# Edge attention of a four-layer graph network: running maxima in two copies, their updates spread over two items, masks made one item earlier

## The chip, the cores and the metric

The kernel runs on one core of one Trainium2 chip. The metric is the device time of one execution in microseconds. Three runs of the kernel before took 4137.4, 4148.22 and 4151.08 us; their median, 4148.22 us, is the time before.

## What is computed

Four graph layers run over 3125 nodes with 256 features and 50000 edges sorted by destination, with a layer normalisation behind each. The change touches the third layer alone, a graph transformer with 4 heads of 64 features:

```python
aw_q_edge = q_att[etype, col_idx]
msg_edge = v_msg[etype, row_idx]
attn_score = jnp.sum(aw_q_edge * k[row_idx], axis=-1)
score = attn_score * (relation_pri[etype] / SQRT_DK)
m = jax.ops.segment_max(score, col_idx, num_segments=n)
ex = jnp.exp(score - m[col_idx])
denom = jax.ops.segment_sum(ex, col_idx, num_segments=n)
agg = jax.ops.segment_sum(alpha[..., None] * msg_edge, col_idx, num_segments=n)
```

The kernel does this as an online softmax: it goes over the edges once, keeps a running maximum per node and head, and rescales what was already summed where the maximum of a node grows.

## The kernel before, in words

`attention_edges` (from L1543) works through 220 items. An item is a pair of tiles of 128 edges each, against one window of 128 destination nodes; 28 batches of up to B = 8 items follow one another, the last one of 4. All engines run one loop over `i`, written out in full; each stage of an item's work stands at a fixed number of iterations behind the item's start (the constants at L1553 to L1562), and semaphores order the engines among each other. A stage of the vector engine (DVE) whose input comes from the same engine waits on a semaphore too.

What an item `k` passes through, in order:

- **Gather.** The GpSimd queue (L1654) gathers the key and value rows of a pair of tiles into `kv`, a ring of 22 pairs, once SyncE has told it that an old pair was summed (L1628 to L1630).
- **Mask.** DVE compares the destination rows with the row number (`masks`, L1840, instruction L1844): the one-hot matrix that spreads node rows over edges, in a ring of 20. The destination rows come by DMA, issued by ScalarE six items ahead (`spread_rows`, L728).
- **Spread q.** TensorE (PE) multiplies the mask with the query rows (`spread_q`, L1670).
- **Scores.** DVE multiplies keys and queries (`multiply`, L1853) and, after a wait on that product, reduces over each head (L1860).
- **Maxima inside a batch.** ScalarE makes a second one-hot matrix, edge by node (`distance` and `one_hot`, L1775 and L1783, `APART` and `HOT` iterations behind, a ring of 16 that the sum in `sum_rows` frees). DVE and PE find each run's largest score by a transpose, a scan and a transpose back (`starts`, `running`, `turn_near`, `turn_scores`, `turn_tops`), PE spreads it to the nodes (`spread_best`, L1703, three groups of at most three items), and DVE makes one candidate per item (`candidates`, L1902 to L1912, the table `found_at`).
- **Running maxima.** `maxima(b)` (L1915) stands in one iteration, `maxed_at`, that is item start + 16. It first waits until PE has read the old maxima for every item of the batch before (`max_spread`, L1919), keeps a copy of the batch's first window in `old` (L1924), updates the window of each of the 8 items (L1930, each after a wait on the one before and followed by a load of the next window's number into a register, L659), and subtracts (L1938) to get how far the first window's maximum grew; ScalarE takes the exponential (`rescale`, L1788).
- **Weights.** PE spreads the maxima over the edges (`spread_max`, L1725, item + 17); DVE subtracts them (`differences`, L1953, item + 18); ScalarE takes the exponential and weighs half of the values (`weigh`, L1796 and L1803); DVE weighs the other half (`weigh`, L1960, item + 19).
- **Sum.** PE sums the weighted rows by node (`sum_rows`, L1713, item + 20) and DVE adds them to the accumulator (`add`, L1980, item + 21; with a rescale first, L1975 and L1977, at the first item of a batch).

So two orders matter. On PE each iteration runs `spread_q(i)`, then the batch's small jobs, then `sum_rows(i - 20)`, then `spread_max(i - 17)` (L1730 to L1744). On DVE each iteration runs this, L1985 to L2006:

```python
masks(i)
repeat(...); starts(...); running(...); candidates(...)
load_open(...); maxima(maxed_at[i])
differences(i - DIFF)
add(i - ADD)
weigh(i - WEIGH)
multiply(i - 1)
```

`multiply` there is the product and the reduction of one item. Instructions of an engine run in program order, so whatever waits in this list holds up all that stands behind it.

Of the kernel before, what the change touches and what calls it, by code (L numbers as in the profile page):

```python
# [25 lines left out]
ALU = mybir.AluOpType  # L26
# [3 lines left out]
P = 128  # L30
# [3 lines left out]
HEADS = 4  # L34
# [22 lines left out]
WINDOWS = NT + 1  # L57
# [1485 lines left out]
def attention_edges(nc, m):  # L1543
# [10 lines left out]
    near_at = {items[0] + 4: b for b, items in enumerate(batches)}  # L1554
    turn_at = {items[0] + B + 1: b for b, items in enumerate(batches)}
    back_at = {items[0] + B + 3: b for b, items in enumerate(batches)}
    best_at = {items[0] + B + 4 + k: (b, items[3 * k:3 * k + 3]) for b, items in enumerate(batches) for k in range(3)}
    found_at = {items[0] + 2 * B - 1: b for b, items in enumerate(batches)}
    maxed_at = {items[0] + 2 * B: b for b, items in enumerate(batches)}
    APART, HOT = 5, 6  # L1560
    SPREAD_BACK, DIFF, WEIGH, SUM, ADD = 17, 18, 19, 20, 21
    total = ITEMS + ADD + 1  # L1562

    with ExitStack() as ctx:
# [18 lines left out]
        scores = sb("scores", [P, 4, B, 2 * HEADS])  # L1583
        diff = sb("diff", [P, 2, 2 * HEADS])
        vx = sb("vx", [P, 3, 2, ACCW])
        old = sb("old", [P, 2, HEADS])
        moved = sb("moved", [P, 2, HEADS])
        factor = sb("factor", [P, 2, HEADS])
        (arrived, released, blank, spread_ready, q_spread, multiplied, scored, repeated, near_turned, near_copied,
# [69 lines left out]
        @block.tensor  # L1659
        def _(pe):  # L1660
            regs = ItemRegisters(pe, m, "edge_q", I_WIN, I_WIN + 1)
            late = ItemRegisters(pe, m, "edge_mx", I_WIN, I_WIN + 1)
            pe.wait_ge(m.q_back, 16)

            def spread_q(i):
                pe.wait_ge(spread_ready, i + 1)
                if i >= 3:
                    pe.wait_ge(multiplied, i - 2)
                for j in (0, 1):
                    mm = pe.matmul(bank(m, SPREAD[i % 3], j * D, (j + 1) * D), mask(i)[:, j * P:(j + 1) * P],  # L1670
                                   window(m.acc, regs.win(i) + 1, 0, D), start=True, stop=True)
                mm.then_inc(q_spread, 1)
                regs.load(i + 1)

            def turn_near(b):
                n = 2 * HEADS * len(batches[b])
                pe.wait_ge(repeated, b + 1)
                if b >= 1:
                    pe.wait_ge(run_ready, b)
                pe.transpose(m.ps[0:n, TURN, 0:P], near_rep[:, b % 2, 0:n], m.ident[:, :]).then_inc(near_turned, 1)  # L1680

            def turn_scores(b):
                n = 2 * HEADS * len(batches[b])
                pe.wait_ge(scored, batches[b][-1] + 1)
                pe.wait_ge(near_copied, b + 1)
                pe.transpose(m.ps[0:n, TURN, 0:P], scores[:, b % 4, 0:len(batches[b]), :].rearrange("p i f -> p (i f)"),
                             m.ident[:, :]).then_inc(score_turned, 1)

            def turn_tops(b):
                n = 2 * HEADS * len(batches[b])  # L1690
                pe.wait_ge(top_ready, b + 1)
                if b >= 1:
                    pe.wait_ge(best_ready, 2 * b)
                pe.transpose(bank(m, BACK, 0, n), tops[0:n, b % 2, :], m.ident[0:n, 0:n]).then_inc(top_turned, 1)

            def spread_best(b, items):
                pe.wait_ge(topx_ready, b + 2)
                for k in items:
                    pe.wait_ge(onehot_ready, k + 1)
                    for j in (0, 1):  # L1700
                        c = 2 * (k % B) + j
                        o = BEST + c * (HEADS + 1)
                        mm = pe.matmul(bank(m, BACK, o, o + HEADS + 1), onehot(k)[:, j * P:(j + 1) * P],  # L1703
                                       topx[:, b % 2, c, :], start=True, stop=True)
                    mm.then_inc(best_spread, 1)

            def sum_rows(k):
                pe.wait_ge(by_dve, k + 1)
                pe.wait_ge(by_act, k + 1)
                if k >= 3:  # L1710
                    pe.wait_ge(added, k - 2)
                for j in (0, 1):
                    mm = pe.matmul(bank(m, MIXED[k % 3], 0, ACCW), onehot(k)[:, j * P:(j + 1) * P], vx[:, k % 3, j, :],  # L1713
                                   start=(j == 0), stop=(j == 1))
                mm.then_inc(summed, 1)

            def spread_max(k):
                pe.wait_ge(maxed, batches[k // B][-1] + 1)
                if k >= 3:
                    pe.wait_ge(diff_ready, k - 2)  # L1720
                if k >= 6:
                    pe.wait_ge(added, k - 5)
                for j in (0, 1):
                    o = AT + j * HEADS
                    mm = pe.matmul(bank(m, MIXED[k % 3], o, o + HEADS), mask(k)[:, j * P:(j + 1) * P],  # L1725
                                   window(m.mx, late.win(k)), start=True, stop=True)
                mm.then_inc(max_spread, 1)
                late.load(k + 1)

            for i in range(total):  # L1730
                if i < ITEMS:
                    spread_q(i)
                if i in near_at:
                    turn_near(near_at[i])
                if i in turn_at:
                    turn_scores(turn_at[i])
                if i in back_at:
                    turn_tops(back_at[i])
                if i in best_at:
                    spread_best(*best_at[i])  # L1740
                if 0 <= i - SUM < ITEMS:
                    sum_rows(i - SUM)
                if 0 <= i - SPREAD_BACK < ITEMS:
                    spread_max(i - SPREAD_BACK)  # L1744
            regs.free()
            late.free()
# [79 lines left out]
        def _(dve):  # L1826
# [20 lines left out]
            def multiply(i):  # L1847
                dve.wait_ge(q_spread, i + 1)
                dve.wait_ge(arrived, regs.need(i))
                if i >= 2:  # L1850
# [3 lines left out]
                                        bank(m, SPREAD[i % 3], 0, 2 * D).rearrange("p (j d) -> p j d", j=2),  # L1854
                                        ALU.mult).then_inc(multiplied, 1)
                regs.load(i + 1)
                dve.wait_ge(multiplied, i + 1)
                if i >= 4 * B:
                    dve.wait_ge(diff_ready, (i // B - 3) * B)
# [52 lines left out]
                nc.vector.tensor_tensor(best2[:, b % 2, 0:len(items), :], two[:, :, 0, :], two[:, :, 1, :],  # L1912
                                        ALU.max).then_inc(best_ready, 1)

            def maxima(b):  # L1915
                items = batches[b]
                dve.wait_ge(best_ready, 2 * b + 2)
                if b >= 1:
                    dve.wait_ge(max_spread, items[0])  # L1919
                    dve.wait_ge(maxed, items[0])  # L1920
                    first = window(m.mx, wins.win(items[0]))
                    if b >= 2:
                        dve.wait_ge(shifted, b - 1)
                    nc.vector.tensor_copy(old[:, b % 2, :], first).then_inc(kept, 1)  # L1924
                    dve.wait_ge(kept, b)
                for k in items:
                    mx = window(m.mx, wins.win(k))
                    if k >= 1:
                        dve.wait_ge(maxed, k)
                    nc.vector.tensor_tensor(mx, mx, best2[:, b % 2, k % B, :], ALU.max).then_inc(maxed, 1)  # L1930
                    wins.load(k + 1)
                    if k == items[0] and b >= 1:
                        home = window(m.mx, into_first(b))
                if b >= 1:
                    dve.wait_ge(maxed, items[-1] + 1)
                    if b >= 3:
                        dve.wait_ge(factored, b - 2)
                    nc.vector.tensor_tensor(moved[:, b % 2, :], old[:, b % 2, :], home, ALU.subtract).then_inc(shifted, 1)  # L1938

            opened = [dve.alloc_register(f"edge_open{k}") for k in (0, 1)]  # L1940

# [1 line left out]
                if 1 <= b < len(batches):  # L1943
                    dve.load([opened[b % 2]], m.items[0:1, batches[b][0], I_WIN:I_WIN + 1])

            def into_first(b):
                return dve.snap(opened[b % 2], min_val=0, max_val=NT)

            def differences(k):
# [32 lines left out]
                into.load(k + 1)  # L1982

            load_open(1)
            for i in range(total):  # L1985
                if i < ITEMS:
                    masks(i)
                if i in repeat_at:
                    repeat(repeat_at[i])
                if i - 2 in near_at:  # L1990
                    starts(near_at[i - 2])
                if i - 1 in turn_at:
                    running(turn_at[i - 1])
                if i in found_at:
                    candidates(found_at[i])
                if i in maxed_at:
                    load_open(maxed_at[i] + 1)
                    maxima(maxed_at[i])
                if 0 <= i - DIFF < ITEMS:
                    differences(i - DIFF)  # L2000
                if 0 <= i - ADD < ITEMS:
                    add(i - ADD)
                if 0 <= i - WEIGH < ITEMS:
                    weigh(i - WEIGH)
                if 1 <= i <= ITEMS:
                    multiply(i - 1)  # L2006
            for r in opened:
                dve.free_register(r)
            regs.free()
# [565 lines left out]
def four_graph_layers(nc, a, out):  # L2575
    with ExitStack() as ctx:
# [72 lines left out]
        m.rstd = sb("rstd", [P, NT])  # L2649
        m.zero = sb("zero", [P, 1])  # L2650
        m.dis = sb("dis", [P, NT])
        m.mx = sb("mx", [P, WINDOWS, HEADS])
        m.bias = sb("bias", [P, 3, D])
        m.skip = sb("skip", [P, NTYPES])

# [63 lines left out]
```

## Time and profile before

| what | value |
|---|---|
| median of three runs | 4148.22 us (4137.4 to 4151.08) |
| the profiled execution's own time | 4139.09 us |
| its span, from the first to the last instruction | 4137.3 us |
| mean granted clock of TensorE, as a share of full speed | 0.862 |
| first and last product of the edge loop (L1853), us from the span's start | 2519.2 and 3536.8 |
| busy over the whole span: PE, DVE, ACT, POOL | 71%, 50%, 33%, 33% |

The span lies 1.8 us below the execution's own time. The edge loop is about a quarter of it. A row of the timeline gives an instruction's start, its length, its engine, its line and in brackets the idle time of that engine before it with what ended it; "issue" means that no event of another instruction ended it.
### The profile page before, as it was taken

The numbers are of one execution on the slowest core, as the hardware profiler recorded it, in microseconds if no ns is written. First come the engines' busy times: TensorE is split into PE (matmuls) and PEld (weight loads), VectorE is DVE, ScalarE is ACT, GpSimd is POOL, SyncE is SP. The second block draws the span as 40 slices with busy tenths as digits, with TensorE's granted clock in tenths as the row PEclk, the third lists the DMA queues.
The fourth block names the chain that finished last, engine by engine and source line by source line (L and its number), as shares of the span: only waits on it lengthen the run. The fifth ranks groups of instructions, "written<-read, shape, count | busy, mean of one in ns | idle before, by whom it ended". The sixth has DMA issues, their size and how long they took to land. (4 is left out here: it accounts for less than half of the span.)

```text
span 4137.3 us, 52206 instructions
## 1 busy us (share of the span) xinstructions
PE 2919.9 (71%) x11271; PEld 1849.7 (45%) x11271; DVE 2054.2 (50%) x5656; ACT 1377.7 (33%) x3675; POOL 1358.5 (33%) x1290
## 2 busy tenths in 40 slices
PE   3993222946666666659996993676676667699999
PEld 1441001423333233336554442565565556548787
DVE  9992200034555555545554443666666666481123
ACT  1320000311222122226884551554445444331211
POOL 2887775034444444420001224333333333000000
PEclk9996666967988888889998995888888887699999
DMA  4430000322333333313445775444444444117465
GB/s 138 154 144 29 23 29 28 156 100 85 104 109 103 105 102 107 100 48 89 128 133 156 317 309 192 125 133 122 127 129 127 125 126 122 50 37 236 152 230 171
DMA packets 215996, 517.18 MB, mean 125 GB/s; under 512 B 50756, under 2 KB 81894, under 8 KB 212006
## 3 DMA queue, kind: packets, MB, share of 16 engines
q0 software_dynamic: 69936, 221.12, 17.1%
q1 hardware_dynamic: 115058, 222.81, 16.2%
q10 hardware_dynamic: 30724, 70.03, 4.7%
q8 instruction: 114, 1.87, 0.2%
q14 instruction: 164, 1.34, 0.1%
HBM read 333.34 MB, written 180.49 MB: 124 GB/s over the span
## 5 line engine op out<-in xcount | busy, mean ns | idle before, releaser
L383 PE MATMUL ps<-w,xt 128*128 128x512 f32 x1000 | 481.4, 642 | 304.4 <-issue 212.4
L1654 POOL DMA_INDIRECT edge_kv<-table,rows_i x391 | 370.7, 948 | 659.2 <-SPq L1630 583.2
L1670 PE MATMUL ps<-acc,x 128*128 x880 | 294.0, 464 | 373.9 <-DVE x L1844 317.4
L331 POOL DMA_INDIRECT records<-rec,slots x391 | 482.6, 1234 | 202.6 <-issue 125.2
L695 POOL DMA_INDIRECT rel_g<-table,rows_i x391 | 389.7, 997 | 471.6 <-SPq L707 378.5
L383 PEld LDWEIGHTS ps<-w,xt 128*128 128x128 f32 x1000 | 203.3, 207 | 565.1 <-issue 469.7
L1173 PE MATMUL ps<-cells_wide,cells_near 128*128 128x448 bf16 x980 | 309.7, 410 | 173.3 <-issue 88.8
L1014 PE MATMUL ps<-rel_g,rel_onehot 128*128 x880 | 299.0, 472 | 144.6 <-issue 89.1
L1670 PEld LDWEIGHTS ps<-acc,x 128*128 128x128 f32 x880 | 176.9, 223 | 410.2 <-issue 391.8
L359 ACT ACTIVATE tb<-ps 128x1024 f32<-128x1024 f32 x125 | 127.7, 1023 | 635.7 <-PE ps L383 250.0
L1207 ACT ACTIVATE q<-ps 128x896 f32<-128x896 f32 x100 | 91.7, 917 | 678.7 <-PE ps L1173 572.4
L1306 PE MATMUL ps<-gcn_parts,gcn_cells 128*128 128x512 f32 x1250 | 305.9, 401 | 12.5 <-DVE gcn_parts L1530 8.0
L1046 DVE TENSOR_TENSOR acc<-acc,ps 128x256 f32 x220 | 92.7, 422 | 416.8 <-PE ps L1014 380.8
L1014 PEld LDWEIGHTS ps<-rel_g,rel_onehot 128*128 128x128 f32 x880 | 177.0, 223 | 252.3 <-issue 233.8
L1173 PEld LDWEIGHTS ps<-cells_wide,cells_near 128*128 128x128 bf16 x980 | 100.4, 102 | 384.3 <-issue 360.6
L1306 PEld LDWEIGHTS ps<-gcn_parts,gcn_cells 128*128 128x128 f32 x1250 | 237.3, 190 | 64.1 <-issue 8.8
L1306 PE MATMUL ps<-conv_parts,conv_cells 128*128 128x512 f32 x625 | 243.9, 452 | 4.2 <-DMA conv_cells<-cells 4.2
L1803 ACT ACTIVATE edge_vx<-edge_kv,edge_vx 128x64 f32 x880 | 234.8, 337 | 33.1 <-ACT edge_vx L1796 1.0
L1271 DVE TENSOR_SCALAR cells_wide<-cells_ids,q 128x896 bf16<-128x896 f16 x490 | 209.9, 464 | 4.4 <-remote 2.1
L1713 PE MATMUL ps<-edge_vx,edge_hots 128*128 128x261 f32 x600 | 196.2, 457 | 12.1 <-DVE edge_vx L1960 12.0
L1796 ACT ACTIVATE edge_vx<-edge_diff 128x8 f32<-128x8 f32 x220 | 46.3, 210 | 470.1 <-DVE edge_diff L1953 427.9
L1853 DVE TENSOR_TENSOR edge_prod<-edge_kv,ps 128x512 f32<-128x512 f32 x220 | 151.2, 687 | 84.5 <-issue 62.1
(395 smaller groups left out, 5057.5 us busy)
## 6 DMA issues: line engine op xcount, KB each, us to landing
gcn_cells<-cells SPq DMA_DIRECT2D x250, 320.0 KB, 3.6
table<-tb SPq DMA_DIRECT2D x125, 512.0 KB
conv_cells<-cells SPq DMA_DIRECT2D x125, 320.0 KB, 3.0
cells<-q ACTq DMA_DIRECT2D x75, 448.0 KB
edge_dst_bc<-dst_rows ACTq DMA_DIRECT2D x110, 256.0 KB
cells<-q ACTq DMA_DIRECT2D x25, 256.0 KB
records<-rec,slots POOLq DMA_INDIRECT x391
rel_g<-table,rows_i POOLq DMA_INDIRECT x391
```

The source lines that it names most:

```text
L331: pool.indirect_dma_start(out=m.records, out_offset=bass.IndirectOffsetOnAxis(ap=slots[:, j:j + 1], axis=0), in_=rec[:, j, :], in_offset=N ...
L383: mm = pe.matmul(bank(m, b + h, 0, 512), xt[:, t % 2, k, :], w20[:, k, c:c + 512], start=(k == 0), stop=(k == 1))
L695: pool.indirect_dma_start(out=m.g[:, 2 * slot_of(p) + j, 0:D], out_offset=None, in_=table, in_offset=bass.IndirectOffsetOnAxis(ap=m.rows_i ...
L1014: mm = pe.matmul(bank(m, i % BANKS, 0, D), m.onehot[:, 2 * k + j, :], window(m.g, slot + j, 0, D), start=(j == 0), stop=(j == 1))
L1173: mm = pe.matmul(out, self.near[:, i // self.BATCH % 2, i % self.BATCH, :], self.wide[:, i % self.HOTS, k * HALF:(k + 1) * HALF], start=Fa ...
L1271: nc.vector.tensor_scalar(self.wide[:, i % self.HOTS, :], self.ids[:, :], self.code_of[:, i:i + 1], None, ALU.is_equal).then_inc(self.wide ...
L1306: mm = pe.matmul(bank(self.m, banks[w % len(banks)], 0, 2 * D), self.a[:, k, at * P:(at + 1) * P], self.m.parts[:, g, :], start=(g == 0), ...
L1654: pool.indirect_dma_start(out=kv[:, p % R, j, :], out_offset=None, in_=m.table8[0:ROWS * RELS8, :], in_offset=bass.IndirectOffsetOnAxis(ap ...
L1670: mm = pe.matmul(bank(m, SPREAD[i % 3], j * D, (j + 1) * D), mask(i)[:, j * P:(j + 1) * P], window(m.acc, regs.win(i) + 1, 0, D), start=Tr ...
L1713: mm = pe.matmul(bank(m, MIXED[k % 3], 0, ACCW), onehot(k)[:, j * P:(j + 1) * P], vx[:, k % 3, j, :], start=(j == 0), stop=(j == 1))
L1803: ins = nc.scalar.activation(vx[:, k % 3, j, h * DK:(h + 1) * DK], rows, ACT.Copy, scale=vx[:, k % 3, j, D + h:D + h + 1])
L1853: nc.vector.tensor_tensor(prod[:, i % 2, :, :], part, bank(m, SPREAD[i % 3], 0, 2 * D).rearrange("p (j d) -> p j d", j=2), ALU.mult).then_ ...
```

## The change

`mx` becomes two copies, one for batches of even number and one for odd ones. A batch carries its first window over from the other copy by one small copy and updates its own copy; the separate buffer `old` goes. `maxima` is cut into ten steps (the copy, eight updates, the subtraction), five in each of two iterations, items start + 15 and + 16, each placed behind another operation of DVE. The wait on `max_spread` becomes one for the batch before the last. `masks` is made for item `i + 1` in iteration `i`, and stands between the product and the reduction, which are parted into `multiply` and `reduce`; the product moves to the front of the iteration. `spread_best` runs in two groups of four, the candidates are taken one iteration earlier, and ScalarE makes its one-hot matrices one iteration earlier.

```diff
-    best_at = {items[0] + B + 4 + k: (b, items[3 * k:3 * k + 3]) for b, items in enumerate(batches) for k in range(3)}
-    found_at = {items[0] + 2 * B - 1: b for b, items in enumerate(batches)}
+    best_at = {items[0] + B + 4 + k: (b, items[4 * k:4 * k + 4]) for b, items in enumerate(batches) for k in range(2)}
+    found_at = {items[0] + 2 * B - 2: b for b, items in enumerate(batches)}
-    APART, HOT = 5, 6
+    APART, HOT = 4, 5
...
-                                   window(m.mx, late.win(k)), start=True, stop=True)
+                                   window(m.mx[:, k // B % 2, :, :], late.win(k)), start=True, stop=True)
...
                 regs.load(i + 1)
+
+            def reduce(i):
                 dve.wait_ge(multiplied, i + 1)
...
-            def maxima(b):
-                items = batches[b]
-                dve.wait_ge(best_ready, 2 * b + 2)
-                if b >= 1:
-                    dve.wait_ge(max_spread, items[0])
+            def maxima(i, part):
+                b, turn = divmod(i - (2 * B - 1), B)
+                if turn > 1 or not 0 <= b < len(batches):
+                    return
+                items, step = batches[b], 5 * turn + part
+                here, there = m.mx[:, b % 2, :, :], m.mx[:, (b + 1) % 2, :, :]
+                if step == 0 and b >= 1:
                     dve.wait_ge(maxed, items[0])
-                    first = window(m.mx, wins.win(items[0]))
                     if b >= 2:
-                        dve.wait_ge(shifted, b - 1)
-                    nc.vector.tensor_copy(old[:, b % 2, :], first).then_inc(kept, 1)
-                    dve.wait_ge(kept, b)
-                for k in items:
-                    mx = window(m.mx, wins.win(k))
+                        dve.wait_ge(max_spread, batches[b - 2][-1] + 1)
+                    nc.vector.tensor_copy(window(here, first_window(b)), window(there, first_window(b))).then_inc(kept, 1)
+                if 1 <= step <= len(items):
+                    k = items[step - 1]
+                    mx = window(here, wins.win(k))
...
                     if k >= 1:
                         dve.wait_ge(maxed, k)
                     nc.vector.tensor_tensor(mx, mx, best2[:, b % 2, k % B, :], ALU.max).then_inc(maxed, 1)
                     wins.load(k + 1)
...
+                if step == 9:
+                    if b >= 1:
+                        dve.wait_ge(maxed, items[-1] + 1)
...
             load_open(1)
+            masks(0)
             for i in range(total):
-                if i < ITEMS:
-                    masks(i)
+                if 1 <= i <= ITEMS:
+                    multiply(i - 1)
...
-                if i in maxed_at:
-                    load_open(maxed_at[i] + 1)
-                    maxima(maxed_at[i])
+                if i + 1 < ITEMS:
+                    masks(i + 1)
+                maxima(i, 0)
+                if 1 <= i <= ITEMS:
+                    reduce(i - 1)
+                maxima(i, 1)
                 if 0 <= i - DIFF < ITEMS:
                     differences(i - DIFF)
+                maxima(i, 2)
                 if 0 <= i - ADD < ITEMS:
                     add(i - ADD)
+                maxima(i, 3)
                 if 0 <= i - WEIGH < ITEMS:
                     weigh(i - WEIGH)
-                if 1 <= i <= ITEMS:
-                    multiply(i - 1)
+                maxima(i, 4)
```

## Rows read from the trace of the kernel before

**Rows 1.** The page's first line: the profiled span.

```profile
span 4137.3 us, 52206 instructions
```

**Rows 2.** Busy time by engine, from the product of item 18 to that of item 219.

```profile
core 0: us, PE busy (x) PEld busy (x) DVE busy (x) ACT busy (x) POOL busy (x), PEclk, DMA share, GB/s
2589.15:3536.80 947.65, 642.07 (x3297) 553.45 (x3296) 619.88 (x1702) 471.35 (x1688) 328.99 (x347) 0.85 0.42 124
```

**Rows 3.** Waits in the same stretch: who for whom, total, times, longest.

```profile
POOL edge_kv L1654 <- SPq L1630: 583.2, 169, 51.6
...
PE ps L1670 <- DVE x L1844: 300.8, 116, 8.9
DVE edge_old L1924 <- issue: 68.2, 24, 3.5
DVE edge_diff L1953 <- PE ps L1725: 62.3, 74, 1.9
DVE mx L1930 <- DVE mx L1930: 61.3, 160, 0.8
```

**Rows 4.** DVE's timeline through one block of maxima and the two items behind it.

```profile
3016.66 0.34 DVE L1844 TENSOR_SCALAR x<-edge_dst_bc,rowid 128x256 f32<-128x256 f32 x1
3019.80 0.17 DVE L1924 COPY edge_old<-mx 128x4 f32 x1 [2.80 <-issue]
3020.20 0.16 DVE L1930 TENSOR_TENSOR mx<-mx,edge_best 128x4 f32 x1 [0.23 <-issue]
3020.75 0.18 DVE L1930 TENSOR_TENSOR mx<-mx,edge_best 128x4 f32 x1 [0.39 <-issue]
...
3023.95 0.16 DVE L1930 TENSOR_TENSOR mx<-mx,edge_best 128x4 f32 x1 [0.37 <-DVE mx L1930]
3024.48 0.16 DVE L1938 TENSOR_TENSOR edge_moved<-edge_old,mx 128x4 f32<-128x4 f32 x1 [0.37 <-DVE mx L1930]
3024.59 0.16 DVE L1953 TENSOR_TENSOR edge_diff<-edge_scores,ps 128x8 f32<-128x8 f32 x1
3024.90 0.49 DVE L1980 SCALAR_TENSOR_TENSOR acc<-acc,carry,ps 128x261 f32 x1 [0.15 <-issue]
3025.45 0.43 DVE L1960 TENSOR_TENSOR edge_vx<-edge_kv,edge_vx 128x256 f32<-128x256 f32 x1
3026.08 0.69 DVE L1853 TENSOR_TENSOR edge_prod<-edge_kv,ps 128x512 f32<-128x512 f32 x1 [0.21 <-issue]
3026.95 0.69 DVE L1860 TENSOR_REDUCE edge_scores<-edge_prod 128x8 f32<-128x512 f32 x1 [0.19 <-DVE edge_prod L1853]
3027.56 0.34 DVE L1844 TENSOR_SCALAR x<-edge_dst_bc,rowid 128x256 f32<-128x256 f32 x1
3027.82 0.15 DVE L1953 TENSOR_TENSOR edge_diff<-edge_scores,ps 128x8 f32<-128x8 f32 x1
3027.89 0.48 DVE L1980 SCALAR_TENSOR_TENSOR acc<-acc,carry,ps 128x261 f32 x1
3028.29 0.42 DVE L1960 TENSOR_TENSOR edge_vx<-edge_kv,edge_vx 128x256 f32<-128x256 f32 x1
3028.67 0.69 DVE L1853 TENSOR_TENSOR edge_prod<-edge_kv,ps 128x512 f32<-128x512 f32 x1
```

**Rows 5.** PE's timeline: one group of `spread_best`, and the iterations around the same block.

```profile
3002.53 1.40 PE L1703 MATMUL ps<-edge_topx,x 128*128 128x5 f32 x12
...
3017.17 1.13 PE L1670 MATMUL ps<-acc,x 128*128 x4 [1.44 <-issue]
3018.13 1.04 PE L1713 MATMUL ps<-edge_vx,edge_hots 128*128 128x261 f32 x4
3019.01 0.50 PE L1725 MATMUL ps<-mx,x 128*128 x4
3028.07 2.07 PE L1670 MATMUL ps<-acc,x 128*128 x4 [8.55 <-DVE x L1844]
```

**Rows 6.** The register loads of one helper line on the sequencers.

```profile
L659 DVEq TENSOR_LOAD <-items x1100: 280/293/1376, 912.5 to 3596.9; - x184
```

More of the change, by code:

```diff
@@ L1585, in attention_edges @@
         vx = sb("vx", [P, 3, 2, ACCW])
-        old = sb("old", [P, 2, HEADS])
         moved = sb("moved", [P, 2, HEADS])
@@ L1913, in candidates @@
                                         ALU.max).then_inc(best_ready, 1)
-            def maxima(b):
-                items = batches[b]
-                dve.wait_ge(best_ready, 2 * b + 2)
-                if b >= 1:
-                    dve.wait_ge(max_spread, items[0])
+            def maxima(i, part):
[5 more added lines that the diff above has]
+                if step == 0 and b >= 1:
                     dve.wait_ge(maxed, items[0])
-                    first = window(m.mx, wins.win(items[0]))
                     if b >= 2:
-                        dve.wait_ge(shifted, b - 1)
-                    nc.vector.tensor_copy(old[:, b % 2, :], first).then_inc(kept, 1)
-                    dve.wait_ge(kept, b)
-                for k in items:
-                    mx = window(m.mx, wins.win(k))
+                        dve.wait_ge(max_spread, batches[b - 2][-1] + 1)
[3 more added lines that the diff above has]
+                    mx = window(here, wins.win(k))
+                    if step == 1:
+                        dve.wait_ge(best_ready, 2 * b + 2)
+                        if b >= 1:
+                            dve.wait_ge(kept, b)
                     if k >= 1:
@@ L1931, in maxima @@
                     wins.load(k + 1)
[L1932 to L1938, printed above, removed]
+                if step == 9:
+                    if b >= 1:
+                        dve.wait_ge(maxed, items[-1] + 1)
+                        if b >= 3:
+                            dve.wait_ge(factored, b - 2)
+                        nc.vector.tensor_tensor(moved[:, b % 2, :], window(there, first_window(b)),
+                                                window(here, first_window(b)), ALU.subtract).then_inc(shifted, 1)
+                    load_open(b + 1)
             opened = [dve.alloc_register(f"edge_open{k}") for k in (0, 1)]
@@ L1944, in load_open, with first_window @@
                     dve.load([opened[b % 2]], m.items[0:1, batches[b][0], I_WIN:I_WIN + 1])
-            def into_first(b):
+            def first_window(b):
                 return dve.snap(opened[b % 2], min_val=0, max_val=NT)
@@ L2651, in four_graph_layers @@
         m.dis = sb("dis", [P, NT])
-        m.mx = sb("mx", [P, WINDOWS, HEADS])
+        m.mx = sb("mx", [P, 2, WINDOWS, HEADS])
         m.bias = sb("bias", [P, 3, D])
```

## The prediction

> **What bounds the kernel now.** I read the page's span first [rows 1], then busy time and waits of the stretch in which every stage of the edge loop runs, then the timelines of DVE and PE through one batch. The stretch from the product of item 18 to that of item 219 takes 947.65 us for 201 items [rows 2], which is 4.71 us an item and 37.7 us a batch of eight. No engine fills it: PE is busy 642.07 us, DVE 619.88, ACT 471.35, POOL 328.99, so DVE works 24.7 us of a batch's 37.7 and PE 25.6, some of that at a low clock. The loop is held by waits between the engines.
>
> The waits say which [rows 3]. POOL waits 583.2 us for pairs to be released: it is ahead, gathers aren't the bound. PE waits 300.8 us for masks, up to 8.9 us at a time; DVE waits 68.2 us at the copy of the first window, 62.3 us at the differences and 61.3 us between the updates of the maxima. The long waits are one place seen from two sides [rows 4, 5]. A mask starts at 3016.66, and DVE then stands until 3019.80: the copy waits for this very iteration's `spread_max`, which PE starts at 3019.01 and which takes 0.50. The row calls the releaser "issue", but PE's row shows the true one. Then come eight updates, 0.53 us from start to start though each is 0.16 long, and the subtraction at 3024.48. The next mask starts at 3027.56; PE has stood 8.55 us, and its next product takes 2.07 us where the one before took 1.13. The granted clock of the stretch is 0.85 [rows 2]: after the stall PE runs at the lower of its two levels (1.2 instead of 2.4 GHz) for a while.
>
> **The change, part by part.** I build the new batch on DVE, since the new order takes DVE's two waits for PE apart.
>
> *One item's six large operations.* With the inputs already there, an item runs from 3026.08 to 3028.67, 2.59 us [rows 4]. In it the product holds the reduction back by 0.87 us from start to start, its own write being awaited; the mask takes 0.26 from its start to the next one's. Moved between product and reduction the mask falls into that gap, which leaves 2.33: the lower end. The upper end is the pattern of an item whose sequencer was held at a wait: 0.31, 0.55 and 0.63 from the difference at 3024.59 to the product, then 0.87 and 0.61, together 2.97. I take 2.45, near the lower, since the masks come early enough that PE's results for difference and sum will usually be there; a register load of 0.29 [rows 6] behind sum and weighing keeps it off the lower end. Eight items: 19.6 us (18.6 to 23.8).
>
> *The batch's small operations* (transposes' inputs, scan, candidates, rescale of the sum) are neither added nor removed. DVE's 24.7 us of a batch hold about 2.65 for each item's six operations (their lengths, 0.16 + 0.49 + 0.43 + 0.69 + 0.69 + 0.34, less some overlap) and 0.165 for each of the ten steps of the maxima, so 24.7 - 21.2 - 1.65 leaves some 2 us; with waits on each other I take 2.4 (2.0 to 3.2).
>
> *The ten steps of the maxima.* Copy, eight updates, subtraction: as many as before. The copy's wait for PE goes, its new one is for the batch before the last, done a batch earlier. A step can cost as little as the 0.11 us from the subtraction's start to the difference's, or the 0.53 of today's chain [rows 4]. The steps before and behind the reduction have a large operation between them, those on either side of the short difference hardly, and each update still brings its register load of 0.29 [rows 6]. The first of each five lies under the product's 0.87 us and costs nothing so long as that gap isn't full. I take 0.28 on the mean: 2.8 us (1.1 to 5.3).
>
> *New and remaining waits.* The candidates now stand behind the product, one iteration earlier, and wait for a group of four items of `spread_best`: three take 1.40 us [rows 5], so four about 1.9. The next mask, and so PE's next product, queues behind that wait. The one-hot ring on ACT is tighter by one item: if PE's sum is late, the exponential behind it is late too. PE waits for ACT before the first group. These meet in two of eight iterations, with PE otherwise an item ahead. Below is zero, above 4 (two groups of four, nothing hidden); today's waits at the differences, 62.3 us over 25 batches, are 2.5. I take 2.0.
>
> *Edits with no price.* The mask an item earlier reuses a slot whose `spread_max` DVE has awaited in the iteration before, and the destination rows on ACT's queue are asked for six items ahead, so five remain; uncovered, a load would stop mask and PE alike. Where `mx` doubles, one memset grows by 104 columns; a mask of 256 takes 0.34 [rows 4], so less than that, once. PE and ACT get no instruction more. POOL and SP are not reordered; at 329 us of 948 POOL can follow a loop a third shorter.
>
> Sum: 19.6 + 2.4 + 2.8 + 2.0 = 26.8 us a batch instead of 37.7. PE must fit: an item's product, sum and spreading take 0.96, 0.88 and 0.50 at the high clock [rows 5], times eight 18.7, plus `spread_best` 3.7, 22.4 in all; it does, and with no long stall the clock should stay high. Saved: 10.9 over 25.1 batches, 274 us, and about 10 for the three blocks of maxima outside the stretch (the first, and two behind the last product), at some 3 us each of the 7.6 that a block takes from mask to difference. The sum stands against the profiled execution, whose own time is 4139.09, 1.8 over its span [rows 1]: 3855. The median of the runs shown, 4148.22, is 9 us higher, so I say 3860. About 0.3%, 12 us, is what a measurement of this kernel can tell from no change.
>
> **A rule that speaks against it.** In the rows the chain's updates are 0.53 us apart, while the difference, which waits for nothing of the subtraction, starts 0.11 behind it [rows 4]. So a dependent step pays about 0.4 us that an independent one doesn't, and a large operation in between should hide that. The Trainium skill ("VectorE: DVE Perf Modes", section "The DRAIN you can't avoid") says otherwise: after each operation the next one starts only when the pipeline is empty, copies with a semaphore after each took as long as copies with one at the end, so an author should save operations and not semaphores. The trace doesn't agree for these small operations, where a successor starts before its predecessor's end. Taken at its word it makes the spread-out chain as dear as the old one, which is the third rival.
>
> **The rivals.**
> - *PE paces the loop* (0.18). The sum of each item waits for DVE's weighing at the end of an iteration, and DVE's difference for PE's spreading behind that sum. If PE gets no lead, an item costs PE's 2.34 + 0.47 of `spread_best` and DVE's 0.31 + 0.55 between difference and weighing, 3.67; eight are 29.4, some 30.5 with what is left of the maxima. Saved 7.2 x 25.1 + 10, so 3950. For it: DVE waits 74 times at the differences [rows 3]. Against it: those waits begin with a mask that comes late, and the mask comes early now.
> - *All tight* (0.12). Items at 2.33, steps at 0.11, no waits: 21.7, less than PE's 22.4; with that, about 24. Saved 13.7 x 25.1 + 10: 3785.
> - *The steps keep their 0.53 us* (0.10). Each is dear wherever it stands, by the register load or the emptying of the pipeline: 5.3 instead of 2.8, 29.3 in all, and 3918. For it: load 0.29 plus the update 0.16 almost fill the 0.53.
> - *Slower* (0.04). PE's clock. If many small waits instead of one long stall leave PE at the low level throughout, its 22.4 us grow as the product did from 1.13 to 2.07: 41 a batch, PE-bound, 3.3 more than now, 4222. It decides from the point where PE's work passes 37.7, 1.68 times the high-clock rows. Against it: under the present stalls the granted clock is 0.85.
> - *Nothing moves* (0.04). The stall comes back elsewhere: `spread_max` of a batch's first item needs all eight updates, and the last now stands behind the sum of the second iteration. If PE arrives there first and DVE behind it, as much is lost as before: 4139. Against it: PE's own sum in that iteration waits for DVE's weighing, which stands behind the last update anyway.
>
> **How the numbers follow.** The forecast has 0.52. Its own range, from the terms' likelier halves (24.5 to 29 us a batch), is 3800 to 3910. The range from 3770 to 3980 adds all of the third rival, most of the PE-paced one and half of the tight one; left out are slower, nothing, and the fringes, about 2 in 10. The terms' upper ends all together (36.1 a batch) would give 4090 and lie in what is left out. Faster by over 0.3%: 0.92; within 0.3%: 0.04; slower: 0.04.
>
> **What would show it.** Right: a batch of 26 to 28 us from product to product; no idle time near 2.8 us ahead of the copy; updates with a large operation between them; PE's wait for masks down from 300.8 us to well under 100 and none near 9 us; a granted clock above 0.95 in the loop; the mask right behind the product and the reduction still 0.87 behind it. Wrong: an item still near 3.7 us with DVE waiting at the differences or the candidates (PE paces); 0.5 us lost behind each update (the steps keep their price); a wait for one-hots or for gathers that wasn't there; or PE's products at 2 us throughout.

## The result, and the profile after

The changed kernel takes 3982.39 us (median of 8 runs, 3975.18 to 3995.27) against 4147.9 us before (8 runs, 4132.34 to 4151.08): a ratio of 0.9616, with a 95% interval from 0.9597 to 0.9635. It is 165 us faster, where 288 were forecast, and lies 2.4 us above the upper end of the range. The profiled execution took 3983.35 us.

Busy time in the view of windows, from the product of item 24 to that of item 216, 24 whole batches:

```profile
core 0: us, PE busy (x) PEld busy (x) DVE busy (x) ACT busy (x) POOL busy (x), PEclk, DMA share, GB/s
2607.16:3375.47 768.31, 672.57 (x3146) 566.01 (x3145) 574.16 (x1632) 457.80 (x1608) 323.22 (x337) 0.81 0.51 149
```

A batch takes 768.31 / 24 = 32.0 us, where it took 37.7 [rows 2] and 26.8 were forecast. PE is now busy 88% of the time, and its granted clock is 0.81, lower than the 0.85 before, where above 0.95 was expected. The waits in the same stretch as far as they answer to [rows 3]:

```profile
POOL edge_kv L1653 <- SPq L1629: 376.9, 145, 12.3
...
PE ps L1712 <- DVE edge_vx L1967: 54.7, 34, 2.5
ACT x L1782 <- PE ps L1712: 41.1, 24, 4.9
...
PE ps L1669 <- DVE x L1843: 17.6, 22, 2.2
DVE edge_diff L1960 <- PE ps L1724: 17.0, 19, 1.8
```

PE's waits for masks are down from 300.8 us to 17.6, and DVE's at the differences from 62.3 to 17.0. PE's new wait is for the weighed rows (L1967), 1.6 us on the mean and up to 2.5, in the iterations with maxima. DVE's timeline through one of these, product to product:

```profile
3011.36 0.69 DVE L1852 TENSOR_TENSOR edge_prod<-edge_kv,ps 128x512 f32<-128x512 f32 x1 [0.51 <-PE ps L1669]
3012.23 0.35 DVE L1843 TENSOR_SCALAR x<-edge_dst_bc,rowid 128x256 f32<-128x256 f32 x1 [0.19 <-issue]
3012.57 0.17 DVE L1926 COPY mx<-mx  x1
3012.68 0.69 DVE L1861 TENSOR_REDUCE edge_scores<-edge_prod 128x8 f32<-128x512 f32 x1
...
3013.99 0.16 DVE L1936 TENSOR_TENSOR mx<-mx,edge_best 128x4 f32 x1 [0.41 <-issue]
3014.62 0.49 DVE L1987 SCALAR_TENSOR_TENSOR acc<-acc,carry,ps 128x261 f32 x1 [0.47 <-PE ps L1724]
3015.16 0.16 DVE L1936 TENSOR_TENSOR mx<-mx,edge_best 128x4 f32 x1
3015.71 0.43 DVE L1967 TENSOR_TENSOR edge_vx<-edge_kv,edge_vx 128x256 f32<-128x256 f32 x1 [0.39 <-issue]
3016.24 0.16 DVE L1936 TENSOR_TENSOR mx<-mx,edge_best 128x4 f32 x1
3016.88 0.69 DVE L1852 TENSOR_TENSOR edge_prod<-edge_kv,ps 128x512 f32<-128x512 f32 x1 [0.47 <-issue]
```

The copy no longer waits. But the mask hasn't fallen into the gap behind the product: it starts 0.87 us behind the product, as late as the reduction did before [rows 4], and the reduction follows 1.32 us behind the product (a median of 1.07 to 1.15 in four of the six items without maxima). And the later steps push the large operation behind them back: 0.39 to 0.47 us of idle time stand ahead of it, and such a step takes 0.55 to 0.64 us from its start to the next operation's. What DVE's sequencer does meanwhile is shown by the view of the register loads' own line, from product to product and then from 3013.9 to 3016.6 (count, then shortest, median and longest in ns, then the first and the last start):

```profile
L659 DVEq TENSOR_LOAD <-items x7: 284/285/731, 3011.4 to 3016.3; - x7
L659 DVEq TENSOR_LOAD <-items x5: 284/285/285, 3014.0 to 3016.3; - x5
```

The longest, 0.731 us from 3011.4 on, is the load of three fields that the product issues for the next item; the mask starts when it is over. The five of 0.285 us stand between the steps, the sum and the weighing.

PE in four windows of the same batch, and its rows where the clock falls:

```profile
2997.20:3007.30 10.10, 10.10 (x69) 8.95 (x68) 8.30 (x23) 8.35 (x31) 5.83 (x6) 1.00 0.63 189
3007.40:3010.70 3.30, 3.30 (x11) 2.74 (x11) 3.01 (x11) 1.46 (x5) 1.46 (x2) 0.50 0.57 168
3010.80:3020.90 10.10, 7.35 (x38) 5.85 (x37) 6.25 (x21) 5.57 (x22) 4.12 (x5) 1.00 0.52 157
3021.10:3027.80 6.70, 6.30 (x18) 5.15 (x18) 5.65 (x16) 3.30 (x12) 1.89 (x2) 0.50 0.36 102
```

```profile
3001.15 1.95 PE L1702 MATMUL ps<-edge_topx,x 128*128 128x5 f32 x16
3002.95 1.13 PE L1712 MATMUL ps<-edge_vx,edge_hots 128*128 128x261 f32 x4
...
3005.23 0.50 PE L1702 MATMUL ps<-edge_topx,x 128*128 128x5 f32 x4
3005.59 1.48 PE L1702 MATMUL ps<-edge_topx,edge_hots 128*128 128x5 f32 x12
3006.93 1.69 PE L1712 MATMUL ps<-edge_vx,edge_hots 128*128 128x261 f32 x4
...
3021.50 2.11 PE L1712 MATMUL ps<-edge_vx,edge_hots 128*128 128x261 f32 x4 [2.00 <-DVE edge_vx L1967]
```

There are two falls to the lower level (1.2 GHz, the 0.50) in this batch. The second follows 2.00 us of waiting for the weighed rows. The first comes with no idle time at all: PE is busy 10.10 of 10.10 us, and what it has just done is two groups of 16 products of five columns each (as the trace counts them; the kernel's text has eight). Ten of the 43 falls in the 24 batches come like this, right behind the second group and with PE busy all the while. At the low level the sum behind takes 1.69 us and later up to 2.1 instead of 1.13.

### The profile page after: what moved, and what is told of

Read it like the earlier page. It is cut to its first block and busy times, and to the rows that moved or that the text cites. A ratio compares the mean times of both kernels' runs of the same rounds, so it can differ in the third digit from the quotient of the medians.

```text
span 3981.6 us, 52233 instructions
## 1 busy us (share of the span) xinstructions
PE 2987.2 (75%) x11271; PEld 1892.1 (48%) x11271; DVE 2033.4 (51%) x5656; ACT 1386.7 (35%) x3675; POOL 1361.4 (34%) x1290
## 5 line engine op out<-in xcount | busy, mean ns | idle before, releaser
L1669 PE MATMUL ps<-acc,x 128*128 x880 | 311.6, 488 | 94.6 <-issue 60.8
L1712 PE MATMUL ps<-edge_vx,edge_hots 128*128 128x261 f32 x600 | 217.2, 496 | 55.9 <-DVE edge_vx L1967 52.7
L1669 PEld LDWEIGHTS ps<-acc,x 128*128 128x128 f32 x880 | 188.7, 237 | 127.1 <-issue 105.1
L847 DVE TENSOR_SCALAR_CACHE_REDUCE acc<-ps,tile_key 128x128 f32<-128x128 f32 x391 | 131.3, 350 | 119.5 <-PE ps L836 72.0
```

## The experiments

The medians stand beside the kernel before as timed in the same batch of runs (4141 to 4145 us). Three theories on the missing 5.2 us a batch were LOADS (the register load behind each step), CHAIN (each step waits for the one before) and PE, later CLOCK (PE's low level). The rows name the lines of each kernel's own file, shifted by a few. The edits are shown shortened: conditions around a call, ends of lines and lines of other places are left out. `Ring` keeps the three fields of an item in registers, for as many items as its three numbers say.

**Loads, chain, place of the steps.**

```diff
 e1_no_window_load
+            regs = Ring((6, 18, 6))
...
-                    wins.load(k + 1)
 e2_one_load, beside it
+            regs = Ring((2, 24, 22))
...
-                rows.load(k + 1)
-                into.load(k + 1)
```

> The changed kernel, but DVE keeps the window numbers of 18 items in registers, filled by the one load of three fields that the product issues anyway, so that the eight loads of 0.29 us between the updates of the maxima go; operations, waits and order stay. Theory LOADS (a step of the maxima costs DVE's sequencer 0.53 us, of which 0.29 is the load): the two iterations with the maxima fall from 5.5 us to about 4.3, a batch from 32.0 to about 29.5, the time from 3982 to between 3890 and 3925. Theory CHAIN (a step costs what it waits for the step before it): no change beyond 12 us. Theory PE (PE's low clock and the groups of spread_best set the batch): 0 to 25 us less.

> As the run without window loads, and the loads behind sum and weighing go too: all numbers of an item come from one load of three fields, 22 to 24 items deep. Theory LOADS: items without maxima lose what of two loads of 0.29 wasn't hidden, so 10 to 60 us below the run without window loads. Theory CHAIN: as the change, within 12 us. Theory PE: within 12 us of the run without window loads.

```diff
 e3_no_chain
-                    if k >= 1:
-                        dve.wait_ge(maxed, k)
-                    nc.vector.tensor_tensor(mx, mx, best2[:, b % 2, k % B, :], ALU.max)
+                    nc.vector.tensor_tensor(apart_mx[:, b % 2, k % B, :], mx, best2[:, b % 2, k % B, :], ALU.max)
```

> The changed kernel, but each update writes its maximum to a place of its own instead of back into the running maxima, which stay at a constant 40, so no update waits for the one before; the loads stay. It leaves the running maxima out. Theory LOADS: within 12 us of the change, iterations with maxima still near 5.5 us. Theory CHAIN: each of 7 waits of about 0.4 us a batch goes, 70 us less. Theory PE: 0 to 25 us less.

```diff
 e4_weigh_first
-                maxima(i, 1)
                 differences(i - DIFF)
-                maxima(i, 2)
                 add(i - ADD)
-                maxima(i, 3)
                 weigh(i - WEIGH)
-                maxima(i, 4)
+                for part in range(1, 5):
+                    maxima(i, part)
```

> The changed kernel, but in an iteration with maxima the second to fifth step stand in a row behind difference, sum and weighing, no longer singly between them. Theory LOADS: the steps cost the same 0.53 us wherever they stand, DVE's iteration stays at 5.5 us; PE gets the weighed rows about 1.6 us earlier in those iterations, so 0 to 50 us less. Theory CHAIN: three more steps a maxima iteration stand right behind one another, 0.4 us each, so 50 to 60 us more. Theory PE: 30 to 60 us less, as PE's waits for the weighing go and its clock stays up.

Measured: 3957.77 without the window loads (ratio 0.9538, 0.9518 to 0.9559), 3920.97 with one load (0.9457, 0.9432 to 0.9481), 3976.68 without the chain (0.9595, 0.9572 to 0.9618), 3978.72 with the steps in a row (0.9591, 0.9567 to 0.9616). CHAIN falls twice over: without the waits, or with the steps right behind one another, the time stays. That the steps stand singly between large operations is worth nothing measurable. In the run with the steps in a row PE's waits for the weighed rows fall from 54.7 to 7.8 us, but those for masks rise from 17.6 to 53.9, and the loop's clock stays at 0.81: that PE gets the weighed rows earlier gains nothing. Without the loads a step in the same place takes 0.22 to 0.33 us, as DVE's timeline of that run shows:

```profile
2978.24 0.16 DVE L1959 TENSOR_TENSOR mx<-mx,edge_best 128x4 f32 x1
2978.57 0.48 DVE L2009 SCALAR_TENSOR_TENSOR acc<-acc,carry,ps 128x261 f32 x1 [0.16 <-issue]
2979.12 0.16 DVE L1959 TENSOR_TENSOR mx<-mx,edge_best 128x4 f32 x1
2979.34 0.43 DVE L1989 TENSOR_TENSOR edge_vx<-edge_kv,edge_vx 128x256 f32<-128x256 f32 x1
```

Yet of the 60 to 90 us that LOADS expected of that run only 25 came, and its profiled batch takes 31.7 us where about 29.5 were expected. The likely reason, not shown by a run of its own, is that PE gives part of it back: its granted clock is 0.81 as before, and ScalarE's two waits for its sums grow from 41.1 and 31.0 us to 48.3 and 58.1.

**PE: the groups, the ring, useless work.**

```diff
 e5_three_groups (e6_groups_alone without the last pair)
-    best_at = {... items[4 * k:4 * k + 4] ... range(2)};  found_at = {items[0] + 2 * B - 2: b ...}
+    best_at = {... items[3 * k:3 * k + 3] ... range(3)};  found_at = {items[0] + 2 * B - 1: b ...}
-    APART, HOT = 4, 5
+    APART, HOT = 5, 6
 e7_ring18
-    MASKS, ONES, TAIL = 20, 16, 19
+    MASKS, ONES, TAIL = 20, 18, 19
```

> The changed kernel with one part undone: spread_best again in three groups (3, 3 and 2 items), the candidates one iteration later, ScalarE's one-hot matrices one iteration later. Theory CLOCK (16 five-column products of spread_best in each of two iterations running leave PE at its low level, and PE then paces the items behind them): the stretches at the low clock that begin in those iterations go, the fourth to sixth item of a batch fall by 2 to 3 us together, the time to between 3900 and 3940. Theory RING (the one-hot ring, tighter by one item, makes ScalarE wait for PE's sum and all behind it late): ScalarE's waits for the sum go, the time falls as much, but the low stretches stay. Theory LOADS: within 12 us of 3982, as DVE's instructions are the same.

> As the run with three groups, but ScalarE's one-hot matrices stay as early as in the changed kernel (APART and HOT 4 and 5), so the ring stays as tight. Theory CLOCK: as the run with three groups, within 12 us. Theory RING: the gain stays away, within 20 us of 3982.

> The changed kernel with a one-hot ring of 18 instead of 16, nothing else. Theory RING: ScalarE's waits for the sum, some 79 us, go, and the time falls by 30 to 60 us. Theory CLOCK: those waits go too, but they only follow PE's slow sums; within 12 us of 3982, the low stretches stay.

> The run with one load of three fields and the three groups together. Theory CLOCK with LOADS: DVE's shorter items can show now that PE keeps its high clock: 3850 to 3890. If the gains don't add: 3900 to 3925.

Measured: 3945.25 with three groups (0.9525, 0.9501 to 0.955), 3959.8 with the groups alone (0.9582, 0.9546 to 0.9619), 3983.06 with the larger ring (0.9626, 0.9601 to 0.965), 3882.03 with one load and three groups (0.9368, 0.934 to 0.9397). The ring by itself is nothing. The groups of four, with what was moved one iteration ahead to suit them, cost about 37 us, a little less than CLOCK expected; by the run that undoes the groups but not the one-hots they cost 23. The gain adds to that of the loads (61 and 37 are 98; 100 were measured). What makes the 15 us between the first two stays open: their intervals touch, and in the profiled executions it is the other way round, 31.2 and 30.9 us a batch. In the traces of all three runs with three groups no fall of the clock comes right behind a group with PE busy all the while.

```diff
 e9_filler (and e10_load_groups_filler on the run with one load and three groups)
                 for k in items:
                     pe.wait_ge(onehot_ready, k + 1)
+                    pe.matmul(bank(m, BACK, 2 * P, 4 * P), m.ident[:, 0:P // 2].bitcast(BF16),
+                              m.ident[:, :].bitcast(BF16), start=True, stop=True)
```

> The changed kernel with useless work added: ahead of the two products of each item in spread_best, one bf16 product of 256 columns whose result nobody reads, 8 more a batch. Theory CLOCK (the run of five-column products lets PE's clock fall though PE never waits): the low stretches that begin there get fewer, and the time falls by 20 to 60 us in spite of the added work. Theory WORK (four items at once are simply too much work in one iteration): 8 products of some 0.15 to 0.3 us more a batch, so 30 to 60 us more.

> The run with one load and three groups, with the same useless products added. Theory CLOCK: 10 to 50 us below the 3882 us of that run. Theory WORK: 20 to 60 us above it.

Measured: 3953.45 (0.9546, 0.9514 to 0.9579) and 3848.94 (0.9296, 0.9262 to 0.933). Eight products a batch that nobody reads make the kernel 29 and 33 us faster. That refutes WORK: it isn't the amount of work in a group that costs. It speaks for CLOCK, the level at which PE runs behind a group: of the ten falls right behind a group with PE busy all the while, the first run has none left. The second had none of these without the products either; there the loop's clock rises from 0.82 to 0.95. Work that shifts the times as much and leaves the clock alone was not tried. Busy time over the same 24 batches, first the changed kernel with the useless products, then the best run:

```profile
2611.67:3344.11 732.44, 632.99 (x3338) 528.49 (x3337) 568.43 (x1632) 456.82 (x1608) 323.27 (x337) 0.87 0.53 156
```

```profile
2601.45:3245.50 644.05, 580.61 (x3338) 492.15 (x3337) 543.83 (x1633) 444.26 (x1608) 327.91 (x338) 0.95 0.60 178
```

More products, and fewer busy microseconds, as the clock is 0.87 and 0.95 instead of 0.81. The best run, 26.8 us a batch, is faster than both kernels: one load of three fields, three groups, useless products.

**Which part of the change gives the gain.**

```diff
 e11_masks_late
+                if i < ITEMS:
+                    masks(i)
                 multiply(i - 1)
-                if i + 1 < ITEMS:
-                    masks(i + 1)
 e12_masks_alone (on the kernel before)
+                multiply(i - 1)
...
+                masks(i + 1)
+                reduce(i - 1)
                 load_open(...); maxima(maxed_at[i])
```

> The changed kernel with the masks made for item i at the start of iteration i, ahead of the product, no longer an item ahead behind it; maxima, copies and groups as changed. Theory LEAD (PE's lead comes from the early mask): PE waits for each mask again, the items without maxima go from 2.6 back to about 3.5 us, 4080 to 4150. Theory MAXIMA (most of the gain is the maxima's): within 40 us of 3982.

> The kernel before with one part of the change alone: the product first, the mask an item ahead between product and reduction; the maxima in one block with one copy and the wait for PE, groups of three as before. Theory LEAD: items without maxima fall from 3.7 to about 2.6 us, the block keeps its 11, so about 32 to 33 us a batch, 3990 to 4030. Theory MAXIMA: within 40 us of 4145.

```diff
 e13_order_undone (on the changed kernel)
+                masks(i)
-                multiply(i - 1)
...
                 maxima(i, 4)
+                multiply(i - 1)
+                reduce(i - 1)
```

> The changed kernel with the whole order of an iteration undone: mask first, then difference, sum and weighing with the steps of the maxima between them, product and reduction together at the end, as before; two copies, ten steps and groups of four stay. Theory ORDER (what gives PE its lead is that the product and the reduction stand between a mask and the next difference): items without maxima are back near 3.6 us, 4080 to 4150. Theory MAXIMA (the lead comes from the end of the long stall): 3970 to 4010.

> The changed kernel with three groups of spread_best and the useless products, all register loads kept; beside the best run it lacks only the one load of three fields. Theory LOADS (24 register loads a batch on DVE's sequencer are a term of their own, of which the clock hid a part): 60 to 100 us above the 3849 us of that run. Theory CLOCK ALONE (with PE at its high clock the loads hide): within 20 us of 3849.

Measured: masks late 3980.47 (0.9635, 0.9582 to 0.9689), order alone 3985.35 (0.9631, 0.9588 to 0.9674), order undone 4060.6 (0.9812, 0.9775 to 0.9848), useless products with three groups and all loads 3945.81 (0.9524, 0.9493 to 0.9556). The order of the iteration by itself, with the maxima still in one block and one copy, gives as much as the whole change, 156 us; everything else without the order gives about half of it, 81 us, so that the two don't add, and 4060.6 lies below the 4080 to 4150 that ORDER expected. The mask an item ahead isn't what does it: made late, but with product and reduction between it and the next difference, the time is the same, though PE waits 107.7 us for masks again. What goes with the order is DVE's wait at the differences for PE: 62.3 us before [rows 3] and 50.6 with the order undone, but 17.0 after the change, 8.7 with the masks late and 0.3 with the order alone. In the run with the order alone the stall is still there, in one item, as DVE's and PE's timelines show:

```profile
3017.78 0.68 DVE L1862 TENSOR_REDUCE edge_scores<-edge_prod 128x8 f32<-128x512 f32 x1
3019.01 0.38 DVE L1926 COPY edge_old<-mx 128x4 f32 x1 [0.56 <-PE ps L1725]
...
3024.26 0.16 DVE L1940 TENSOR_TENSOR edge_moved<-edge_old,mx 128x4 f32<-128x4 f32 x1 [0.37 <-DVE mx L1932]
```

```profile
3025.71 2.11 PE L1713 MATMUL ps<-edge_vx,edge_hots 128*128 128x261 f32 x4 [6.39 <-DVE edge_vx L1962]
```

So the new order shrinks the copy's wait, in these rows from 2.80 us [rows 4] to 0.56, without a second copy. On the mean of 24 batches the item with the block takes 9.5 us instead of 11.1, so LEAD's 11 for it was too much, and the other seven take 21.9 together instead of 26.8. What the second copy and the spread steps save beside it, 40 us (3985 to 3945 with three groups), the groups of four take away again.

The last run is 97 us above the best one, from which it differs by the loads alone; beside the groups of four the same loads were worth 61 us, and beside three groups without the useless products 63. The useless products, in turn, bring nothing beside three groups with all loads kept (3945.81 against 3945.25), though the loop's granted clock is 0.88 there against 0.84. So what the loads cost and what the clock costs depend on each other.

## Why the prediction was wrong

By its own steps, a batch of 32.0 us against 26.8:

- **One item's six operations.** Taken at 2.45; undisturbed items measure 2.59 and 2.53 from product to product. 0.8 us a batch too low. I took the 0.87 us between product and reduction for the product's own write and let the mask fall into it. But the load of three fields, 0.73 us on the sequencer, stands there too, and the mask waits behind it: it starts 0.87 us behind the product and the reduction 1.07 to 1.15. With one load for all, where the sequencer has less to do between the products, the mask follows by 0.60 and the reduction by 0.86 in two of the items without maxima, and one of the two takes 2.32 us, the 2.33 of the lower end.
- **Small operations.** Taken at 2.4, measured near 2.3 (items with the scan 3.25, about 0.7 over a plain one; rescale 0.55, starts and candidates about 1).
- **The ten steps: the term that failed.** Taken at 0.28 each, 2.8 us. The two items with maxima take 5.5 us each, 5.9 over two plain ones: 0.59 a step, above even the upper end of 0.53. I read the 0.53 of the old chain as a wait for the step before, which a large operation in between would hide. It is the sequencer's time for register load and address, and large operations in between don't hide it: the steps in a row cost the same, a step without its load 0.22 to 0.33. The row for it was quoted [rows 6], and the third rival named the load; I gave it 0.10.
- **Remaining waits and the clock.** Taken at 2.0, measured about 3.4 (what the other terms leave of the 32.0). The step that failed beside it is the sentence that "with no long stall the clock should stay high". The clock is 0.81. Its falls follow two kinds of short causes in place of the long stall: waits of up to 2.5 us for weighed rows that the steps now push back, and groups of 16 five-column products with no idle time at all. Undoing the groups was worth 23 to 37 us; taking the waits for weighed rows away, with the steps in a row, nothing. "PE must fit" was worked out at the high clock only.
- **The cause of the gain.** I gave it to the early masks and to the end of the stall. The order of the iteration alone gives 156 of the 165 us; all the rest alone gives 81. Fewer waits for masks did come, 300.8 us to 17.6, but the late mask gives the same time.
- **The rivals.** The time lies nearest to the PE-paced one (3950), but its mechanism didn't come: plain items take 2.6 us and not 3.67, and DVE waits 17.0 us at the differences. What came is the steps at their old price (3918), with a part of the low clock that only the slower rival named; each was reckoned alone. Together they come to 26.8 + 2.5 for the steps + 1.4 for PE, 30.7, and with the plain items' 0.8 to 31.5. A range that let two rivals hold at once would have held the result.
- **The sums.** Two slips change nothing: the terms' upper ends come to 36.3, not 36.1, and 3855 with 9 more is 3864. That the best run takes the forecast's 26.8 us a batch is chance: its loads and its products are others.

On the rule that spoke against the change: two runs bear on it. Steps without waits between them, and steps in a row, cost what spread ones do. So the 0.4 us that I took for the price of a dependent step is not that. The Trainium skill ("VectorE: DVE Perf Modes", section "Rules for kernel authors") advises to save operations and not semaphores, and the run without the waits agrees, 3976.68 against 3982.39. The emptying of the pipeline, which the page gives as the reason, can make up no more than the 0.22 to 0.33 us of a step without its load.

On the clock: the fall at 3007.4 comes behind 10.10 us of unbroken work. The Trainium skill ("TensorE: Matmul & The Clock Gate", section "What's actually happening") has the clock follow how busy the array has recently been; the useless products, which raise the loop's clock from 0.81 to 0.87, agree with that.

## What to carry to other kernels

Before spreading a chain of small operations, ask what the time between them is: take away the wait in one run and the register loads in another. Price each register load as an instruction of its engine's sequencer, and get all fields of an item in one load. Put work of the same engine between an operation that starts another engine and the one that needs its answer; that gave more here than removing the visible stall (156 us against 81, though the 81 hold the groups of four). A bound from a busy engine's rows holds only at the clock of those rows.

## What was unexpected of the hardware

Eight more products a batch made the kernel 0.7% faster. Waiting for nothing didn't keep TensorE at its high level: groups of 16 products of five columns in two successive iterations were followed by a granted clock of 0.50 in ten of 24 batches, and in none with three groups or with the useless products. A register load holds up an engine that looks idle: behind the load of three fields, 0.73 us, the mask starts 0.87 us after the product. Keeping what that load brings in registers, for up to 24 items, replaces 24 loads of 0.29 us a batch, worth 61 us beside the change's clock and 97 us at a better one.
